# A fused two-layer Perceiver kernel: another slot order in its first attention, and the maximum's row sent by ScalarE

## The chip, the cores and the metric

The kernel runs on one core of a Trainium2 chip. The core has five engines that run on their own and meet at semaphores: TensorE (PE in the rows; its weight loads are the rows PEld), VectorE (DVE), ScalarE (ACT), GpSimd (POOL) and SyncE (SP), which computes nothing and issues DMAs. The metric is the device time of one call in microseconds. Before the change it is 974.68 us, the median of three runs (972.63 to 974.90). The profile is one execution more.

## The reference, cut to what matters

The whole program is two layers, each with a cross attention, a self attention or a scan, and a feed-forward part. The change touches only the very first piece, the cross attention of layer 0, of 256 query tokens over 4096 context tokens with 16 heads of 16 numbers each:

```
q = (x @ Wq)        # 256 x 256, 16 heads of 16
k = (context @ Wk)  # 4096 x 256
v = (context @ Wv)
scores = einsum('bhid,bhjd->bhij', q, k) * 16 ** -0.5
attn = softmax(scores, axis=-1)          # per head 256 x 4096
out = einsum('bhij,bhjd->bhid', attn, v) @ Wo
```

A head's softmax needs each query's maximum over 4096 scores before the first exponential.

## The kernel before, in words

Each head computes its scores twice. The first time they lie with the queries on the partitions, for the maximum: eight **chunks** of 128 queries by 1024 keys (`scores(h, s)`, line 592, two matmuls each), which VectorE reduces one by one (`take_max`, line 1432) and joins after the eighth (`keep_max`, line 1438). TensorE turns the 256 negated maxima into a row (`max_row`, line 608, called M below), VectorE splits the row into a high and a low part (`split_row`, lines 1444 and 1446), and a small DMA (`load_max`, line 337, tile qst from rows) puts both into two rows of the head's query stack qst, so that the second computation subtracts the maximum inside the matmul.

The second time the scores lie with the keys on the partitions: 16 **slots** of 256 keys by 256 queries (`scores_t`, line 600, here T). ScalarE takes the exponential of each (line 1011), and TensorE multiplies four slots at a time with the values (`weigh`, line 617, here W). Weighted sums and the softmax's denominators gather in one PSUM bank for each parity of the head; VectorE copies them out when the head is done (`keep_head`, line 1472), and SP spreads them with eight DMAs (`gather_head`, lines 409 and 410). T runs two slots ahead of W's slot count (AHEAD = 2). A slot waits for the exponential two slots before it, since there are two PSUM banks for it.

The heads overlap: while head h goes through its slots j = 0 to 15, the chunks 6 and 7 of head h+1 and 0 to 5 of head h+2 are computed between them. Where each stands is a table of slots (S_NEXT, S_AFTER), written out by hand and read by both TensorE's and VectorE's programs. M for head h+1 stands at slot 6 (M_AT). Two pairs of PSUM banks take the chunks, so chunk s waits until VectorE has reduced chunk s-2.

SP's program is one fixed order. For each head it is: the row of maxima for the next head, then three DMAs of 256 KB for half a stack of keys (kst, for ten of the heads), three DMAs of 16 KB and one of 14 KB for the queries of the head four later (qst), and the eight DMAs of the head's sums. In the last four heads weights of later parts are loaded between them. `keep_head(h)` waits on the semaphore `o_in` until the sums of all heads before h have landed. T of head h+1 waits at its first slot for the row of maxima (`m_in`); this slot is computed at j = 14 of head h.

One **batch** below is four slots with their two chunks and one W; a head is four batches.

Of the kernel before, what the change touches and what calls it, by code (L numbers as in the profile page):

```python
# [9 lines left out]
F32 = mybir.dt.float32  # L10
# [15 lines left out]
H = 16  # L26
# [3 lines left out]
SLOTS = 16  # L30
# [24 lines left out]
def perceiver_kernel(nc, A, out):  # L55
    ctx = ExitStack()
    with ctx:
        sems = {}

        def S(name):  # L60
            if name not in sems:
                sems[name] = ctx.enter_context(nc.semaphore(name))
            return sems[name]
# [38 lines left out]
        qst = sb("qst", [P, 4, T], F32R, ph1)  # L102
# [36 lines left out]
        mrow = rows[:, :, :].bitcast(F32R)  # L139
# [152 lines left out]
            nc.scalar.copy(dst[:, :, :], bank(b)).then_inc(S("zT_kept"), 1)  # L292


        S_NEXT = {0: 6, 2: 7}
        S_AFTER = {4: 0, 6: 1, 8: 2, 10: 3, 12: 4, 14: 5}
        EARLY = 6
        M_AT = 6
        WEIGHT_BANK = (3, 6, 7)
        AHEAD = 2  # L300

# [32 lines left out]
        def _(sp):  # L334
            def move(to, rows_, done):

                sp.dma_start(to.bitcast(F32), rows_.bitcast(F32)).then_inc(S(done), 16)
# [57 lines left out]
                sp.dma_start(qst[b + 48:b + 62, h % 4, :].bitcast(F32), rows_scratch[2:16, 0:T])\  # L395
                    .then_inc(S(f"q_in{h % 4}"), 16)

            def load_max(h):
                sp.wait_ge(S("mrow_ready"), h + 1)
                b = 64 * (h % 2) + 49  # L400
                move(qst[b:b + 2, h % 4, :], mrow[96:97, :, :], "m_in")

            def gather_head(h):

                sp.wait_ge(S("o_staged"), h + 3)
# [66 lines left out]
                    load(wgg[:, :, :], rows2(A["WgT"]), "rest_in")  # L472
                    load(wgc[:, :, :], rows2(A["WcT"]), "rest_in")

            load_max(0)
            for p in range(PAIRS):
                if p == PAIRS - 2:
                    for n in range(STACKS):
                        sp.wait_ge(S(f"kst_in{n}"), 96 * ((PAIRS - 1 - n) // STACKS + 1))
                load_max(2 * p + 1)  # L480
                if 1 <= p <= PAIRS - STACKS:
                    load_stack(p + STACKS - 1, 1)
                if p + 2 < PAIRS:
                    load_queries(2 * p + 4)
                else:
                    load_weights(3 * (p - PAIRS + 2))
                gather_head(2 * p)
                if p + 2 >= PAIRS:
                    load_weights(3 * (p - PAIRS + 2) + 1)
                if p + 1 < PAIRS:  # L490
                    load_max(2 * p + 2)
                    if p + 2 < PAIRS:

                        if p + STACKS < PAIRS:
                            sp.wait_ge(S("st_full"), 2 * SLOTS * (p + 1))
                            load_stack(p + STACKS, 0)
                        load_queries(2 * p + 5)
                    else:
                        load_weights(2)
                gather_head(2 * p + 1)  # L500
# [30 lines left out]
        def _(pe):  # L531
# [43 lines left out]
            for n in range(16):  # L575
                s = n % 2
# [28 lines left out]
            def max_row(h):  # L605

                for t in range(TT):
                    last = nc.tensor.matmul(bank(6 + h % 2)[96:97, t * P:(t + 1) * P], mx[:, h % 2, t:t + 1], ident[:, :],
                                            start=True, stop=True)
                last.then_inc(S("mrow_full"), 1)  # L610
# [11 lines left out]
            def pair(p):  # L622
                for i in range(2 * SLOTS):
                    par, j = divmod(i, SLOTS)
                    h = 2 * p + par
                    g, s = (h + 1, S_NEXT[j]) if j in S_NEXT else (h + 2, S_AFTER[j]) if j in S_AFTER else (H, 0)
                    if g < H:
                        if g % 2 == 0 and s == 0:

                            pe.wait_ge(S(f"kst_in{g // 2 % STACKS}"), 96 * (g // 2 // STACKS + 1))  # L630
                        if s == 0:
                            pe.wait_ge(S(f"q_in{g % 4}"), 64 * (g // 4 + 1))
                        pe.wait_ge(S("s_free"), 8 * g + s + 1)
                        scores(g, s)
                    if j == M_AT and h + 1 < H:
                        pe.wait_ge(S("m_ready"), h + 2)
                        pe.wait_ge(S("mrow_ready"), h + 1)
                        pe.wait_ge(S("o_staged"), h + 2)
                        max_row(h + 1)
                    n = 2 * SLOTS * p + i + AHEAD  # L640
                    if n < SLOTS * H:
                        slot_t(n)
                    if j % BATCH == BATCH - 1:
                        if j < BATCH:
                            pe.wait_ge(S("o_staged"), h + 1)
                        pe.wait_ge(S("exp_done"), 2 * SLOTS * p + i + 3)
                        for k in range(j - BATCH + 1, j + 1):
                            weigh(p, par, k)

            def slot_t(n):  # L650
                h, j = divmod(n, SLOTS)
                if j == 0:
                    pe.wait_ge(S("m_in"), 16 * (h + 1))
                pe.wait_ge(S("exp_done"), n + 1)
                scores_t(h, j)
# [86 lines left out]
            for n in range(2):  # L742
                for k in range(2):
                    b = (4 + k if n == 0 else 6 + k)
# [193 lines left out]
        def _(act):  # L938
# [64 lines left out]
                nc.scalar.copy(AMT[:, g % 2, :, :], bank(4 + g % 2)).then_inc(S("AMT_kept"), 1)  # L1003


            for p in range(PAIRS):
                for i in range(2 * SLOTS):
                    act.wait_ge(S("st_full"), p * 32 + i + 1)

                    act.wait_ge(S("pv_done"), p * 32 + (i + 1))  # L1010
                    nc.scalar.activation(prob[:, i % BUFS, :], bank(4 + i % 2), ACT.Exp, scale=HD ** -0.5)\  # L1011
                        .then_inc(S("exp_done"), 1)

            def copy(to, frm, waits, done):
                for name, v in waits:
# [12 lines left out]
            for n in range(2):  # L1028
                for k in range(2):
                    b = (4 + k if n == 0 else 6 + k)  # L1030
# [48 lines left out]
            for n in range(8):  # L1079
                t, h = divmod(n, 4)  # L1080
# [215 lines left out]
        def _(dve):  # L1296
# [86 lines left out]
            f = lambda v: v.rearrange("p d j -> p (d j)")  # L1383
# [65 lines left out]
            def slots(p, first, after, last_pair=False):  # L1449

                for i in range(first, after):
                    par, j = divmod(i, SLOTS)
                    if j in S_NEXT and not (last_pair and par == 1):
                        s = S_NEXT[j]
                        dve.wait_ge(S("s_full"), p * 16 + (8 * (par + 1) + s + 1))
                        take_max(s, (par + 1) % 2)
                        if s == 7:
                            keep_max((par + 1) % 2, p * 2 + (par + 1))
                    if j in S_AFTER and not last_pair:
                        s = S_AFTER[j]  # L1460
                        dve.wait_ge(S("s_full"), p * 16 + (8 * (par + 2) + s + 1))
                        take_max(s, par)
                    if j == M_AT + 1 and not (last_pair and par == 1):
                        split_row(p * 2 + (par + 1), (par + 1) % 2)
                    if i == SLOTS + LATE - 1:
                        keep_head(p * 2, 0)

# [6 lines left out]
            for h, n in ((0, 8), (1, EARLY)):  # L1474
# [3 lines left out]
                if h == 0:  # L1478
# [1 line left out]

                    dve.wait_ge(S("K_out"), 17 * 16)
                    split_row(0, 0)
            LATE = 3
            slots(0, 0, LATE)
            with dve.Fori(0, PAIRS - 1) as p:
                slots(p, LATE, 2 * SLOTS)
# [394 lines left out]
```

## Time and profile before

| | |
|---|---|
| median of 3 runs | 974.68 us |
| the profiled execution | 971.58 us |
| its span, first to last instruction | 969.8 us |
| first attention: first T to last T | 215.2 to 455.1 us |
| PE busy in the span | 635.1 us (65%) |
| DVE busy | 663.5 us (68%) |
| ACT busy | 443.7 us (46%) |
| PE busy from 280 to 320 us | 37.52 of 40 us, granted clock 1.00 |
| DVE busy from 280 to 320 us | 28.52 of 40 us |
| ACT busy from 280 to 320 us | 22.50 of 40 us |

The profile's span is cut by stage: the first attention is about a quarter of it, and engines that bound other stages say nothing here. The table's last three lines are a stretch inside the stage. A row of the timeline gives the start in us, the time that the merged instructions cover, the engine, the line, the operation, the tiles, the count, and in brackets the idle time ahead of it with what ended it. A merged row's time reaches to the end of its last matmul, which the next row overlaps; so the time that TensorE's work takes is read from start to start.

### The profile page before, as it was taken

How to read it: one execution, taken by the hardware profiler on the slowest of the kernel's cores; microseconds unless marked ns; L12 is line 12 of the kernel's file. 1: busy time of each engine (PE TensorE's matmuls, PEld its weight loads, DVE VectorE, ACT ScalarE, POOL GpSimd, SP SyncE). 2: the span in 40 equal slices, each digit the busy share in tenths (PEclk: the TensorE clock that was granted, in tenths of full speed). 3: DMA queues.
4: the chain of work that ended last, by engine and by line, in shares of the span. 5: the costliest groups of instructions: out<-in, count | busy, mean ns of one | idle time of the engine just before them, and what ended most of it. 6: DMA issues, size and time to landing. Idle time of an engine off the chain costs nothing.

```text
span 969.8 us, 12037 instructions
## 1 busy us (share of the span) xinstructions
PE 635.1 (65%) x3994; PEld 419.0 (43%) x3994; DVE 663.5 (68%) x1417; ACT 443.7 (46%) x746; POOL 241.2 (25%) x183
## 2 busy tenths in 40 slices
PE   5766401189999998997482237755558076747998
PEld 2355301146555555554241123322235074637997
DVE  3889957876776676762278642999996954236776
ACT  2368546615555555556013014545547330235664
POOL 3055625500000000000153400003330300007996
PEclk9978755559999999999585556878769589768999
DMA  8000591050646455233710120000000009500000
GB/s 200 10 23 3 66 121 25 3 66 9 72 52 76 59 68 68 36 128 109 256 24 0 41 90 1 0 0 1 0 0 1 0 3 415 253 0 1 2 1 12
DMA packets 33866, 55.68 MB, mean 57 GB/s; under 512 B 13416, under 2 KB 28520, under 8 KB 31600
## 3 DMA queue, kind: packets, MB, share of 16 engines
q1 hardware_dynamic: 33808, 54.94, 26.6%
q8 instruction: 32, 0.52, 0.2%
q14 instruction: 26, 0.21, 0.1%
HBM read 38.90 MB, written 1.31 MB: 41 GB/s over the span
## 4 chain that ended last, share of the span: by engine, by line
DVE 27%; PE 12%; ACT 4%; issue 4%; POOL 3%; DVEq 0%; ACTq 0%; POOLq 0%
DVE y L1640 6%; DVE EB L1682 3%; POOL prod L1250 3%; PE PS L805 2%; DVE m L1644 2%; DVE h_part L1788 2%; DVE euc L1804 2%; DVE zT L1646 2%; ACT h_part L1017 1%; DVE hw L1805 1%; PE PS L816 1%; DVE euc L1803 1%; PE PS L695 1%; PE PS L862 1%; PE PS L902 1%
## 5 line engine op out<-in xcount | busy, mean ns | idle before, releaser
L1432 DVE TENSOR_REDUCE mxp<-PS 128x1 f32<-128x1024 f32 x128 | 150.9, 1220 | 67.0 <-PE PS L592 67.0
L1011 ACT ACTIVATE prob<-PS 128x512 f32<-128x512 f32 x256 | 139.0, 595 | 100.2 <-PE PS L600 96.7
L600 PE MATMUL PS<-qst,kst 128*128 128x256 f32 x512 | 99.5, 307 | 15.5 <-DMA qst<-rows 11.7
L600 PEld LDWEIGHTS PS<-qst,kst 128*128 128x128 f32 x512 | 77.1, 192 | 53.3 <-ACT prob L1011 28.3
L592 PE MATMUL PS<-kst,qst 128*128 128x512 f32 x256 | 94.4, 456 | 1.5 <-DVE mxp L1432 1.5
L581 PE MATMUL PS<-UV 128*16 128x16 f32 x512 | 16.2, 185 | 96.7 <-POOL UV L1221 59.9
L1640 DVE MAX8 y<-Asc 128x8 f32<-128x64 f32 x512 | 65.6, 211 | 15.5 <-ACT Asc L1073 15.2
L1267 POOL TENSOR_TENSOR AM<-AM,EB 128x4096 f32<-128x4096 f32 x4 | 35.5, 8866 | 150.5 <-ACT EB L1098 150.5
L617 PE MATMUL PS<-prob,vst 128*17 128x256 f32 x1024 | 69.1, 388 | 0.9 <-ACT prob L1011 0.9
L1237 POOL MEMSET wraw<- 64x512 f32 x1 | 0.5, 519 | 275.2 <-DVE zT L1497 275.2
L902 PE MATMUL PS<-z_part,gu_part 128*128 128x256 f32 x432 | 61.9, 295 | 5.8 <-POOL gu_part L1277 5.6
L902 PEld LDWEIGHTS PS<-z_part,gu_part 128*128 128x128 f32 x432 | 56.1, 198 | 7.0 <-issue 6.3
L581 PEld LDWEIGHTS PS<-UV 128*16 128x16 f32 x512 | 14.6, 101 | 100.4 <-POOL UV L1221 63.3
L592 PEld LDWEIGHTS PS<-kst,qst 128*128 128x128 f32 x256 | 42.7, 205 | 33.4 <-issue 17.5
L816 PE MATMUL PS<-k1T,wout 128*128 128x512 f32 x64 | 40.6, 721 | 16.6 <-ACT Asc L1073 16.6
L816 PE MATMUL PS<-k1T,wo 128*128 128x512 f32 x64 | 38.7, 690 | 18.2 <-ACT Asc L1073 16.6
L1073 ACT ACTIVATE Asc<-PS 128x512 f32<-128x512 f32 x64 | 36.3, 595 | 28.1 <-PE PS L818 28.1
L1277 POOL TENSOR_TENSOR gu_part<-gup,gu_part 128x512 fp32r<-128x512 f32 x32 | 46.9, 1466 | 3.4 <-ACT gu_part L1017 3.2
L286 PE MATMUL PS<-ident,z 128*128 128x128 f32 x32 | 8.4, 414 | 57.1 <-DVEq L1579 19.8
L540 PE MATMUL PS<-ctxT,wk 128*128 128x512 f32 x64 | 31.6, 657 | 14.0 <-DMA ctxT<-in_ctxT_dram 9.9
L1682 DVE SCALAR_TENSOR_TENSOR EB<-Asc,m,EB 128x4096 f32<-128x4096 f32 x8 | 35.9, 4485 | 6.4 <-ACT EB L1082 6.1
L1082 ACT ACTIVATE EB<-Asc,small 128x4096 f32<-128x4096 f32 x8 | 29.6, 3698 | 19.9 <-DVE small L1676 19.9
(340 smaller groups left out, 1324.8 us busy)
## 6 DMA issues: line engine op xcount, KB each, us to landing
kst<-k_hi SPq DMA_DIRECT2D x32, 256.0 KB, 6.5
gup<-in_gupT_dram SPq DMA_DIRECT2D x4, 2048.0 KB, 24.1
kst<-k_lo SPq DMA_DIRECT2D x16, 256.0 KB, 8.6
down<-in_downT_dram SPq DMA_DIRECT2D x4, 1024.0 KB, 26.0
ctxn<-in_ctx_dram SPq DMA_DIRECT2D x1, 3072.0 KB, 11.0
ctxT<-in_ctxT_dram SPq DMA_DIRECT2D x4, 512.0 KB, 6.2
opart<-ostage SPq DMA_DIRECT2D x128, 16.0 KB, 2.1
ctxT<-in_ctxT_dram SPq DMA_DIRECT2D x1, 2048.0 KB, 12.4
```

The lines of the kernel that those rows point to most:

```text
L592: last = nc.tensor.matmul(bank(2 * (s % 2) + u), qst[:, h % 4, t * P:(t + 1) * P], kst[:, h // 2 % STACKS, c * 1024 + u * 512:c * 1024 + ( ...
L600: last = nc.tensor.matmul(bank(4 + j % 2)[:, u * T:(u + 1) * T], kst[:, h // 2 % STACKS, (2 * j + u) * P:(2 * j + u + 1) * P], qst[:, h % ...
L617: last = nc.tensor.matmul(bank(6 + par)[b:b + HD + 1, 0:T], vst[:, kt, p * 2 + par, :], prob[:, j % BUFS, u * T:(u + 1) * T], start=(kt < ...
L816: nc.tensor.matmul(bank(c % 4), q1[h][:, t * P:(t + 1) * P], k1T[:, c * 512:(c + 1) * 512], start=True, stop=False)
L902: last = nc.tensor.matmul(bank(n % 3)[:, g * T:(g + 1) * T], gu_part[:, n % 3, wp, k, g * I:(g + 1) * I], z_part[:, zp, k, :], start=(k + ...
L1011: nc.scalar.activation(prob[:, i % BUFS, :], bank(4 + i % 2), ACT.Exp, scale=HD ** -0.5)\
L1073: nc.scalar.activation(Asc[:, n % 3, c * 512:(c + 1) * 512], bank(c % 4), ACT.Copy, scale=32 ** -0.5)\
L1267: nc.gpsimd.tensor_tensor(AM[:, :], AM[:, :], EB[:, n % 2, :], ALU.add).then_inc(S("E_added"), 1)
L1277: nc.gpsimd.tensor_tensor(parts[:, 1], gu_of(n), parts[:, 0].bitcast(F32), ALU.subtract)\
L1432: nc.vector.reduce_max(mxp[:, n, s:s + 1], PS[:, 2 * (s % 2):2 * (s % 2) + 2, :].rearrange("p a b -> p (a b)"), AX).then_inc(S("s_free"), 1)
L1640: last = nc.vector.max(cand[:, 8 * c:8 * c + 8], a[:, PART * c:PART * (c + 1)])
L1682: link(stt(EB[:, s, :], Asc[:, n % 3, :], m8[:, s, TOP - 1:TOP], EB[:, s, :], ALU.is_ge, ALU.mult, accum_out=small[:, 68 + s:69 + s]))
```

## The change

The chunks no longer stand alone at every second slot but in twos: 6 and 7 of the next head at slot 1, and 0 and 1, 2 and 3, 4 and 5 of the head after it at slots 5, 9 and 13. Inside a slot, T is issued before M and the chunks. M stands at slot 5 ahead of the slot's chunks, and VectorE splits its row ahead of their reductions. VectorE copies a finished head's sums (`keep_head`) before it reduces the chunks 6 and 7 (LATE = 1 instead of 3). The row of maxima leaves SP's queue: ScalarE issues its DMA behind the exponential of slot 9 (M_OUT), after a wait for the row and one for the head's queries.

```diff
-        S_NEXT = {0: 6, 2: 7}
-        S_AFTER = {4: 0, 6: 1, 8: 2, 10: 3, 12: 4, 14: 5}
+        S_NEXT = {1: (6, 7)}
+        S_AFTER = {5: (0, 1), 9: (2, 3), 13: (4, 5)}
         EARLY = 6
-        M_AT = 6
+        M_AT = 5
+        M_OUT = 9
...
-            def load_max(h):
-                sp.wait_ge(S("mrow_ready"), h + 1)
-                b = 64 * (h % 2) + 49
-                move(qst[b:b + 2, h % 4, :], mrow[96:97, :, :], "m_in")
...
-            load_max(0)
             for p in range(PAIRS):
...
-                load_max(2 * p + 1)
...
-                    load_max(2 * p + 2)
...
+                    n = 2 * SLOTS * p + i + AHEAD
+                    if n < SLOTS * H:
+                        slot_t(n)
+                    if j == M_AT and h + 1 < H:
+                        pe.wait_ge(S("m_ready"), h + 2)
+                        pe.wait_ge(S("mrow_ready"), h + 1)
+                        pe.wait_ge(S("o_staged"), h + 2)
+                        max_row(h + 1)
...
+            def send_max(h):
+
+                act.wait_ge(S("mrow_ready"), h + 1)
+                act.wait_ge(S(f"q_in{h % 4}"), 64 * (h // 4 + 1))
+                act.dma_start(qst[64 * (h % 2) + 49:64 * (h % 2) + 51, h % 4, :].bitcast(F32), mrow[96:97, :, :].bitcast(F32))\
+                    .then_inc(S("m_in"), 16)
+
+            send_max(0)
...
+                    h, j = 2 * p + i // SLOTS, i % SLOTS
+                    if j == M_OUT and h + 1 < H:
+                        send_max(h + 1)
...
-            LATE = 3
+            LATE = 1
```

TensorE's program for two batches in the middle of the stage, the first without M and the second with it, before the change (names as above: kst with qst at line 592 is a chunk, qst with kst at line 600 is two T, ident with mx is M, prob with vst is W):

```order
L592 MATMUL PS<-kst,qst 128x512 x2
L600 MATMUL PS<-qst,kst 128x256 x4
L592 MATMUL PS<-kst,qst 128x512 x2
L600 MATMUL PS<-qst,kst 128x256 x4
L617 MATMUL PS<-prob,vst 17x256 x8
L592 MATMUL PS<-kst,qst 128x512 x2
L600 MATMUL PS<-qst,kst 128x256 x4
L592 MATMUL PS<-kst,qst 128x512 x2
L608 MATMUL PS<-ident,mx 1x128 x2
L600 MATMUL PS<-qst,kst 128x256 x4
L617 MATMUL PS<-prob,vst 17x256 x8
```

The same two batches after the change, where the lines stand seven lower in number (585 for a chunk, 593 for T, 601 for M, 610 for W):

```order
L593 MATMUL PS<-qst,kst 128x256 x4
L585 MATMUL PS<-kst,qst 128x512 x4
L593 MATMUL PS<-qst,kst 128x256 x4
L610 MATMUL PS<-prob,vst 17x256 x8
L593 MATMUL PS<-qst,kst 128x256 x4
L601 MATMUL PS<-ident,mx 1x128 x2
L585 MATMUL PS<-kst,qst 128x512 x4
L593 MATMUL PS<-qst,kst 128x256 x4
L610 MATMUL PS<-prob,vst 17x256 x8
```

Between the two groups of T there now stand two chunks instead of one, and M has moved ahead of the chunks 0 and 1.

SP's program for one head before the change (kst are keys, q_scratch queries, opart the sums, and the row of maxima is qst from rows):

```order
L337 DMA qst<-rows 2x1x256
L337 DMA kst<-k_hi 16x4096 x2
L337 DMA kst<-k_lo 16x4096
L337 DMA qst<-q_scratch 16x256 x3
L395 DMA qst<-rows_scratch 14x256
L409 DMA opart<-ostage 16x256
L410 DMA opart<-ostage 16x1x256
```

The last two rows stand four times there. ScalarE's program after the change, from the start of the stage (line 1012 is the exponential, 1003 the DMA of the row):

```order
L1003 DMA qst<-rows 2x1x256
L1012 ACT_TABLE_LOAD
L1012 ACTIVATE prob<-PS 128x512 x10
L1003 DMA qst<-rows 2x1x256
L1012 ACTIVATE prob<-PS 128x512 x16
L1003 DMA qst<-rows 2x1x256
```

The row of maxima is gone from SP's order and stands once per 16 exponentials in ScalarE's. What else SP issues is unchanged and in the same order.

VectorE's program around the end of a head, after the change (1436 reduces a chunk, 1474 copies the sums, 1442 joins the maxima, 1448 and 1450 split the row):

```order
L1436 TENSOR_REDUCE mxp<-PS 128x1
L1472 ISA
L1473 ISA
L1474 COPY ostage<-PS 113x256
L1460 REGISTER_ALU
L1436 TENSOR_REDUCE mxp<-PS 128x1
L1460 REGISTER_ALU
L1436 TENSOR_REDUCE mxp<-PS 128x1
L1441 ISA
L1442 TENSOR_REDUCE mx<-mxp 128x2
L1448 CAST rows<-PS 1x256
```

Before, the copy stood behind both reductions and the join; now it stands ahead of all three.

## Rows read from the trace of the kernel before

**Rows 1.** Timeline, TensorE, two batches: start us, us, engine, line, operation, tiles, count, idle.

```profile
262.80 0.73 PE L592 MATMUL PS<-kst,qst 128*128 128x512 f32 x2
263.37 0.64 PE L600 MATMUL PS<-qst,kst 128*128 128x256 f32 x4
263.84 0.63 PE L592 MATMUL PS<-kst,qst 128*128 128x512 f32 x2
264.45 0.30 PEld L600 LDWEIGHTS PS<-qst,kst 128*128 128x128 f32 x2 [0.41 <-ACT prob L1011]
265.38 1.06 PE L617 MATMUL PS<-prob,vst 128*17 128x256 f32 x16
266.37 0.73 PE L592 MATMUL PS<-kst,qst 128*128 128x512 f32 x2
...
267.42 0.62 PE L592 MATMUL PS<-kst,qst 128*128 128x512 f32 x2
...
267.97 0.60 PE L608 MATMUL PS<-ident,mx 128*1 128x128 f32 x4
268.50 0.73 PE L600 MATMUL PS<-qst,kst 128*128 128x256 f32 x4
...
269.17 1.06 PE L617 MATMUL PS<-prob,vst 128*17 128x256 f32 x16
...
270.15 0.73 PE L592 MATMUL PS<-kst,qst 128*128 128x512 f32 x2
```

**Rows 2.** Timeline, VectorE, the same stretch.

```profile
263.57 2.35 DVE L1432 TENSOR_REDUCE mxp<-PS 128x1 f32<-128x1024 f32 x2 [1.79 <-PE PS L592]
...
265.96 0.16 DVE L1438 TENSOR_REDUCE mx<-mxp 128x2 f32<-128x8 f32 x1
266.16 0.43 DVE L1472 COPY ostage<-PS 113x256 f32<-113x256 f32 x1
...
269.99 0.43 DVE L1446 TENSOR_TENSOR rows<-PS,rows 1x256 fp32r<-1x256 f32 x1
```

**Rows 3.** Timeline, TensorE, where T waits for the row of maxima.

```profile
261.15 0.73 PE L600 MATMUL PS<-qst,kst 128*128 128x256 f32 x4 [0.82 <-DMA qst<-rows]
...
429.42 0.74 PE L600 MATMUL PS<-qst,kst 128*128 128x256 f32 x4 [1.89 <-DMA qst<-rows]
...
430.08 1.82 PE L617 MATMUL PS<-prob,vst 128*17 128x256 f32 x16
```

**Rows 4.** Timeline, SP's queue, one head, from one row of maxima to the next.

```profile
259.46 0.62 SPq L337 DMA_DIRECT2D qst<-rows  x1
260.12 1.17 SPq L337 DMA_DIRECT2D kst<-k_hi  x2
...
263.06 5.62 SPq L337 DMA_DIRECT2D qst<-q_scratch  x3
...
269.17 0.51 SPq L409 DMA_DIRECT2D opart<-ostage  x1
...
274.16 0.62 SPq L337 DMA_DIRECT2D qst<-rows  x1
```

**Rows 5.** Timeline, SP's queue, first load of keys, and the row ending the tenth.

```profile
245.41 1.17 SPq L337 DMA_DIRECT2D kst<-k_hi  x2
...
397.13 0.62 SPq L337 DMA_DIRECT2D qst<-rows  x1
```

**Rows 6.** Timeline, TensorE: the first instruction of head 1, of 12 and of 14.

```profile
233.27 0.73 PE L592 MATMUL PS<-kst,qst 128*128 128x512 f32 x2
...
400.47 0.73 PE L592 MATMUL PS<-kst,qst 128*128 128x512 f32 x2
...
431.83 1.22 PE L592 MATMUL PS<-kst,qst 128*128 128x512 f32 x2
```

**Rows 7.** DMA issues: tiles, queue, count, KB each, median us from issue to landing.

```profile
opart<-ostage SPq DMA_DIRECT2D x128, 16.0 KB, 2.1
```

**Rows 8.** Timeline, TensorE: second batch and last batch of head 14.

```profile
436.08 0.73 PE L600 MATMUL PS<-qst,kst 128*128 128x256 f32 x4
...
445.37 0.73 PE L600 MATMUL PS<-qst,kst 128*128 128x256 f32 x4
```

More of the change, by code:

```diff
@@ L625, in pair @@
                     h = 2 * p + par
-                    g, s = (h + 1, S_NEXT[j]) if j in S_NEXT else (h + 2, S_AFTER[j]) if j in S_AFTER else (H, 0)
-                    if g < H:
+                    n = 2 * SLOTS * p + i + AHEAD
[6 more added lines that the diff above has]
+                        max_row(h + 1)
+                    g, chunks = (h + 1, S_NEXT[j]) if j in S_NEXT else (h + 2, S_AFTER.get(j, ()))
+                    for s in chunks if g < H else ():
                         if g % 2 == 0 and s == 0:
@@ L634, in pair @@
                         scores(g, s)
[L635 to L642, printed above, removed]
                     if j % BATCH == BATCH - 1:
@@ L1452, in slots @@
                     par, j = divmod(i, SLOTS)
-                    if j in S_NEXT and not (last_pair and par == 1):
-                        s = S_NEXT[j]
+                    if j == M_AT and not (last_pair and par == 1):
+                        split_row(p * 2 + (par + 1), (par + 1) % 2)
+                    for s in S_NEXT.get(j, ()) if not (last_pair and par == 1) else ():
                         dve.wait_ge(S("s_full"), p * 16 + (8 * (par + 1) + s + 1))
@@ L1458, in slots @@
                             keep_max((par + 1) % 2, p * 2 + (par + 1))
-                    if j in S_AFTER and not last_pair:
-                        s = S_AFTER[j]
+                    for s in S_AFTER.get(j, ()) if not last_pair else ():
                         dve.wait_ge(S("s_full"), p * 16 + (8 * (par + 2) + s + 1))
                         take_max(s, par)
-                    if j == M_AT + 1 and not (last_pair and par == 1):
-                        split_row(p * 2 + (par + 1), (par + 1) % 2)
                     if i == SLOTS + LATE - 1:
```

## The prediction

> **What bounds the kernel now.** The chain that ended last says little of this stage, so I read it from the timeline. First TensorE's row of instructions in one head, from start to start; then VectorE's and ScalarE's beside it; then SP's queue over the whole stage; last the first rows of heads, to see the period that comes out.
>
> A batch without M has one chunk in 0.57 us (262.80 to 263.37), two T in 0.47, one chunk in 0.61, two T in 0.93 and W in 0.99: 3.57 us [rows 1]. The second two T are slower than the first because each waits for an exponential: their weight load has 0.41 us of idle time ended by ScalarE. Only one chunk stands between the two groups of T, and that is shorter than ScalarE's way from one to the other. In the batch with M this cover is long enough: two T take 0.67 us there and the batch 3.78 [rows 1]. A head of free-running TensorE is thus 3 x 3.57 + 3.78 = 14.5 us.
>
> The measured period is longer. Head 1 starts at 233.27 and head 12 at 400.47: 167.2 us for eleven heads, 15.2 each [rows 6]. The difference is the wait for the row of maxima: 0.82 us of it in one head, 1.89 in another [rows 3]. Why it is late shows in SP's queue, which has no gap in it: keys at 260.12, three loads of queries that hold the queue for 5.62 us behind those keys, sums from 269.17, and only then the row of maxima at 274.16 [rows 4]. From the first load of keys at 245.41 to the row at 397.13 behind the tenth cycle there are 151.7 us, 15.2 per head [rows 5], the same as TensorE's period. So between head 1 and head 12 the bound is SP's queue, handed on to TensorE through the row of maxima; from head 12 on it is TensorE with its waits for ScalarE. ScalarE itself is busy for little more than half of the time, VectorE for about 10.9 us in a head: 4 x 2.35, 0.16, 0.43 and twice 0.43 [rows 2].
>
> **The slot order.** With two chunks between the groups of T the exponentials are done before they are asked for. A batch becomes two T 0.47, two chunks, two T 0.67, W 0.99. Two chunks in a row aren't in a row of the steady part; two single ones would cost 1.14, and as one changeover to T falls away I take 1.04 (0.95 to 1.14). Batch: 3.17 us. M adds its 0.53 [rows 1], and T ahead of M instead of a chunk costs 0.67 instead of 0.47, so that batch has 3.90. A free head is 3 x 3.17 + 3.90 = 13.4 us, 1.1 less than before.
>
> **M moved ahead, to slot 5.** M needs the join of the maxima of the chunks 6 and 7, which now start at 0.47 us of the head. VectorE starts 0.77 behind a chunk's start, takes 2.35 for two and 0.20 to join [rows 1, 2]: ready at 3.8. TensorE gets there at 3.17 + 0.67 = 3.84. The wait is zero but so is the slack: what delays VectorE at the head's start now delays M, the chunks and T behind it one for one. Before, M stood almost half a batch later. The split of the row (0.9 us) now lies ahead of chunks 0 and 1 on VectorE. Its reductions end at about 7.8 us of the head; the chunk that needs the second one's bank is due at about 8.1. Cost nothing.
>
> **The copy of the sums moved ahead.** `keep_head` now stands in front of the reductions of 6 and 7 and waits for the sums of the head before to have landed. It costs 0.43 [rows 2] in a gap of 1.2 us before the first reduction can start, so nothing, if the sums are there. It may start up to 0.8 us into the head. Before it ran at 3.4 us of the head (266.16 against 262.80), so the sums' deadline comes 2.6 us earlier, while the queue that brings them is the full one.
>
> **The row's DMA from SP to ScalarE.** SP loses 0.62 + 0.04 us per head [rows 4]. On ScalarE it stands behind the exponential of slot 9, sent at 6.5 to 7 us of the head, when the row (ready at about 5.4) waits already; it is needed at about 11.5. Before, T went on 1.7 us after the DMA's start (259.46 to 261.15 [rows 3, 4]), so it is about 3 us early and the waits of [rows 3] go. Issuing may hold ScalarE's sequencer 0.6 us, as it held SP's, once per head; the next exponential is due 0.5 us later or more, so I cost it at nothing; without that cover it is at most 0.6 us x 15 heads = 9. The Trainium skill (DMA: Bandwidth & Descriptors, Issuing engines are not separate DMA queues) says that DMAs of several issuers run on the same 16 engines and that a second issuer only saves the sequencer's time of issue; by it the gain on SP is this 0.66 us and no more, the figure that I use from the rows.
>
> **What is late next.** Not TensorE: its free head is 13.4, while SP's cycle without the row is (151.7 - 9 x 0.66) / 10 = 14.6 us [rows 5]; the shortest one is 14.04 (260.12 to 274.16, [rows 4]). SP now delays through the sums: `keep_head` waits for them, VectorE for it, M for VectorE. So heads go at SP's pace again, only without the row in it.
>
> **The sum.** Head 0: T stands ahead of the chunk while the exponential's table loads, and the clock is low; about 0.8 us lost, 0.7 won in its other batches. Head 1 starts at 233.2 as before. The first load of keys waits for the last T of head 1, before 12.1 us into the head (245.41 - 233.27 [rows 5, 6]), now 3.17 + 3.90 + 3.17 + 0.67 = 10.9: 244.1. Ten cycles of together 145.8 end at 389.9. Their last sums land 1.5 us later (2.1 from issue [rows 7] less the issue's 0.6) and may be 0.8 late: head 12 starts at 390.6 instead of 400.47, 9.9 us gained. Heads 12 and 13 took 431.83 - 400.47 = 31.4 [rows 6], with the wait of 1.89 and a W behind it of 1.75 instead of 0.99 [rows 3]; now 2 x 13.4: 4.6 gained. Head 14 has no chunks after its first: 445.37 - 431.83 = 13.5 [rows 6, 8], now 3.17 + 3 x 3.10 (the batches from 436.08 on [rows 8]): 1.1 gained. Head 15 and all behind it is as before. Together 15.6 us. The profiled execution, 971.58, becomes 956; it is 3.1 under the median of 974.68, so the median becomes 959.1.
>
> **The rivals.**
> A, TensorE's pace: if SP's cycle is shorter than 14.6 without the row, or the sums have more slack than I count, head 12 starts as early as 233.2 + 11 x 13.4 = 380.7, another 9.9 us: 949. With all cycles at 14.04 it is 953.5. For it: the spread of the cycles; against: ten in a row had 15.2.
>
> B, the row's DMA still costs the way that SP's DMAs take, only on another queue: SP's cycle stays 15.2, head 12 starts at 244.1 + 151.7 + 0.7 = 396.5, and 9.7 us are left: 965. Or ScalarE's sequencer is held by 2.5 us as SP's is (5.62 for three loads, [rows 4]): T waits for about 1 us in each head, 13.4 becomes 14.4, which hides under SP's 14.6 but costs 3 us in heads 12 to 14: 962. The skill's same page (Queues, rings and completion order) says that SP and ScalarE have rings of their own but no descriptor generator of their own; that speaks for B.
>
> C, the slow one: ScalarE's DMA stands behind the whole backlog of keys. Its sequencer then stops in the middle of the exponentials. SP itself is held from 260.12 to 263.06 and 2.5 more for the first queries, 5.4 us [rows 4]. T of slot 12 has about 1.6 us of slack to the exponential of slot 10, so TensorE loses 3.8: 13.4 + 3.8 = 17.2 per head against 15.2, 20 us over ten heads, less the 5.7 of heads 12 to 14: 989. It decides against the change from a hold of about 3.5 us per head. Against it: keys are issued around the head's end and are through at 7 to 8 us of the next head, just when the row is sent.
>
> D, nothing: the gain is given back by waits of VectorE for sums that are later than I count. From 2 us more per head on, nothing is left.
>
> **How the numbers follow.** My forecast, SP's pace without the row (954 to 963): 0.52. A (946 to 954): 0.16. B (962 to 970): 0.18. C 0.07, D 0.07. A measurement of this kernel can tell 0.3%, 2.9 us, from no change. Forecast, A and B all lie below 971.8, so faster is 0.86; D is the same, 0.06 with a little of it slower; slower 0.08. The range of 8 in 10 takes in most of A and B: 949 to 968.
>
> **What would show it.** Right: two T behind two chunks with no idle time ended by ScalarE; batches of 3.1 to 3.2 us; no wait for the row of maxima; heads 12 and 13 at 13.4 us each; heads 4 to 11 at 14.6, with VectorE's copy of the sums waiting for the DMAs of opart and M waiting for the join. SP's queue without a gap. Wrong: batches still of 3.5 us (the order does nothing); heads at 13.4 throughout (A); exponentials held at the DMA of line 1003 or T waiting for the row (B, C); a lower granted clock between head 2 and head 14, which at fewer than a tenth of the time at half speed would already cost more than the slot order gains.

## The result, and the profile after

The changed kernel takes 958.46 us, the median of four runs (957.17 to 961.26), against 973.65 for the kernel before (971.18 to 974.90, four runs). The ratio is 0.9845, with a 95% interval of 0.9822 to 0.9869: 15.2 us less. The prediction had 959.1 (and 956 for the profiled execution, which took 959.58).

| | before | after |
|---|---|---|
| the profiled execution | 971.58 us | 959.58 us |
| first chunk to the end of zT | 195.52 to 469.62: 274.1 us | 198.04 to 456.06: 258.0 us |
| M of head 1 to M of head 15 | 212.8 us | 199.5 us |
| PE / DVE / ACT busy in the span | 635.1 / 663.5 / 443.7 us | 624.1 / 662.6 / 443.8 us |

zT is what VectorE makes of the last sums, so the second line is the whole stage. It gained 16.1 us. The two profiled executions differ by only 12.0, since the parts around the stage came out differently as well: the first chunk stood 2.5 us later in the one of after, and what follows the stage was longer by some 1.5. That is why the stage is compared from its own first chunk. Times of after that are set against times of before have the 2.52 us taken off where the text says "from the first chunk".

TensorE in two batches of after, the answer to [rows 1]:

```profile
244.07 0.54 PEld L593 LDWEIGHTS PS<-qst,kst 128*128 128x128 f32 x4 [0.42 <-ACT prob L1012]
244.08 0.74 PE L593 MATMUL PS<-qst,kst 128*128 128x256 f32 x4
244.66 1.09 PE L585 MATMUL PS<-kst,qst 128*128 128x512 f32 x4
245.59 0.67 PE L593 MATMUL PS<-qst,kst 128*128 128x256 f32 x4
246.19 1.06 PE L610 MATMUL PS<-prob,vst 128*17 128x256 f32 x16
247.18 0.74 PE L593 MATMUL PS<-qst,kst 128*128 128x256 f32 x4
...
250.28 0.74 PE L593 MATMUL PS<-qst,kst 128*128 128x256 f32 x4
251.03 0.60 PE L601 MATMUL PS<-ident,mx 128*1 128x128 f32 x4
```

Read from start to start: two T 0.58, two chunks 0.93, two T 0.60, W 0.99. That is 3.10 us where it was 3.57. The second pair of T, behind the two chunks, has no idle time any more; what is left of the wait for ScalarE stands ahead of the first pair, overlapped by W: the weight load at 244.07 shows 0.42 us idle, ended by the exponential. From M to M a head that nothing holds takes 13.15 us (237.88 to 251.03).

VectorE and ScalarE in the head that starts there, for [rows 2]:

```profile
247.60 0.41 DVE L1474 COPY ostage<-PS 113x256 f32<-113x256 f32 x1
248.43 2.35 DVE L1436 TENSOR_REDUCE mxp<-PS 128x1 f32<-128x1024 f32 x2 [0.41 <-PE PS L585]
250.81 0.16 DVE L1442 TENSOR_REDUCE mx<-mxp 128x2 f32<-128x8 f32 x1
251.76 0.43 DVE L1448 CAST rows<-PS 1x256 fp32r<-1x256 f32 x1 [0.79 <-PE PS L601]
```

The copy of the sums lies in the gap ahead of the reductions, as predicted, and the join at 250.81 ends 0.06 us before TensorE's M. The slack is really nothing.

```profile
253.02 0.60 ACT L1012 ACTIVATE prob<-PS 128x512 f32<-128x512 f32 x1 [1.11 <-PE PS L593]
253.31 0.57 ACTq L1003 DMA_DIRECT2D qst<-rows  x1
253.51 0.59 ACT L1012 ACTIVATE prob<-PS 128x512 f32<-128x512 f32 x1
```

The row's DMA takes 0.57 us of ScalarE's sequencer, and the exponential at 253.51 starts beside it without idle time of its own. No wait for the row is left in after; [rows 3] have gone.

SP's queue, in the cycle that answers to [rows 4]:

```profile
258.85 1.22 SPq L338 DMA_DIRECT2D kst<-k_hi  x2
260.12 1.70 SPq L338 DMA_DIRECT2D kst<-k_lo  x1
261.86 5.87 SPq L338 DMA_DIRECT2D qst<-q_scratch  x3
267.77 0.41 SPq L396 DMA_DIRECT2D qst<-rows_scratch  x1
...
272.58 0.59 SPq L406 DMA_DIRECT2D opart<-ostage  x1
273.21 1.23 SPq L338 DMA_DIRECT2D kst<-k_hi  x2
```

258.85 to 273.21 is 14.36 us without a gap. The ten cycles reach from 244.85 to 391.67, 146.8 us or 14.7 each: more than TensorE's 13.15. What that does is seen where the last of them hands over to head 12. First SP's queue there:

```profile
391.04 0.59 SPq L406 DMA_DIRECT2D opart<-ostage  x1
391.67 1.50 SPq L338 DMA_DIRECT2D qst<-q_scratch  x3
```

Then VectorE at the copy of the sums, and behind it TensorE at M:

```profile
393.21 0.42 DVE L1474 COPY ostage<-PS 113x256 f32<-113x256 f32 x1 [2.11 <-DMA opart<-ostage]
393.74 2.35 DVE L1436 TENSOR_REDUCE mxp<-PS 128x1 f32<-128x1024 f32 x2
396.12 0.16 DVE L1442 TENSOR_REDUCE mx<-mxp 128x2 f32<-128x8 f32 x1
```

```profile
396.34 0.60 PE L601 MATMUL PS<-ident,mx 128*1 128x128 f32 x4 [1.90 <-DVE mx L1442]
396.87 1.51 PE L585 MATMUL PS<-kst,qst 128*128 128x512 f32 x4
398.18 1.05 PE L593 MATMUL PS<-qst,kst 128*128 128x256 f32 x4
399.16 1.91 PE L610 MATMUL PS<-prob,vst 128*17 128x256 f32 x16
401.00 0.74 PE L593 MATMUL PS<-qst,kst 128*128 128x256 f32 x4
```

SP issues the last part of a head's sums at 391.04. The copy that waits for them starts 2.2 us later. VectorE has waited 2.11 us for them, copies the next head's, reduces two chunks, joins, and TensorE has waited 1.90 us at M. One late DMA passes through three engines. In the view of waits, over the whole first attention (engine, what waited, for what: us in total, times, longest), it is two lines:

```profile
DVE ostage L1474 <- DMA opart<-ostage: 15.0, 9, 2.7
PE PS L601 <- DVE mx L1442: 13.9, 10, 2.5
```

The second line alone would send one to VectorE's reductions. The first, with nearly the same total and count, says what they wait for. (One of the ten waits at M, 1.51 us, is that of head 0, where no sums are under way; nine are left, as many as there are waits for sums.)

### The profile page after: what moved, and what is told of

Its sections match the earlier page's. It is cut to its first block, busy times and chain, and to the rows that moved or that the text cites. A ratio compares the mean times of both kernels' runs of the same rounds, so it can differ in the third digit from the quotient of the medians.

```text
span 957.8 us, 12047 instructions
## 1 busy us (share of the span) xinstructions
PE 624.1 (65%) x3989; PEld 425.8 (44%) x3994; DVE 662.6 (69%) x1417; ACT 443.8 (46%) x746; POOL 244.1 (25%) x183
## 4 chain that ended last, share of the span: by engine, by line
DVE 27%; PE 12%; ACT 4%; issue 4%; POOL 3%; DVEq 0%; ACTq 0%; POOLq 0%
DVE y L1642 6%; DVE EB L1684 3%; POOL prod L1254 3%; PE PS L798 2%; DVE m L1646 2%; DVE h_part L1790 2%; DVE euc L1806 2%; DVE zT L1648 2%; ACT h_part L1021 1%; DVE hw L1807 1%; PE PS L809 1%; DVE euc L1805 1%; PE PS L688 1%; PE PS L855 1%; PE PS L895 1%
## 5 line engine op out<-in xcount | busy, mean ns | idle before, releaser
L593 PE MATMUL PS<-qst,kst 128*128 128x256 f32 x512 | 93.7, 305 | 2.6 <-ACT prob L1012 2.6
L585 PE MATMUL PS<-kst,qst 128*128 128x512 f32 x256 | 81.4, 442 | 1.5 <-DVE mxp L1436 1.5
L574 PEld LDWEIGHTS PS<-UV 128*16 128x16 f32 x512 | 14.7, 101 | 99.9 <-POOL UV L1225 63.5
L585 PEld LDWEIGHTS PS<-kst,qst 128*128 128x128 f32 x256 | 46.2, 206 | 18.7 <-DVE mxp L1436 10.5
L809 PE MATMUL PS<-k1T,wout 128*128 128x512 f32 x64 | 40.6, 721 | 16.9 <-ACT Asc L1077 16.6
L809 PE MATMUL PS<-k1T,wo 128*128 128x512 f32 x64 | 38.7, 690 | 18.4 <-ACT Asc L1077 16.6
L1281 POOL TENSOR_TENSOR gu_part<-gup,gu_part 128x512 fp32r<-128x512 f32 x32 | 47.2, 1474 | 3.3 <-ACT gu_part L1021 3.2
## 6 DMA issues: line engine op xcount, KB each, us to landing
ctxn<-in_ctx_dram SPq DMA_DIRECT2D x1, 3072.0 KB, 10.9
```

The costliest lines, as they stand in the source:

```text
L585: last = nc.tensor.matmul(bank(2 * (s % 2) + u), qst[:, h % 4, t * P:(t + 1) * P], kst[:, h // 2 % STACKS, c * 1024 + u * 512:c * 1024 + ( ...
L593: last = nc.tensor.matmul(bank(4 + j % 2)[:, u * T:(u + 1) * T], kst[:, h // 2 % STACKS, (2 * j + u) * P:(2 * j + u + 1) * P], qst[:, h % ...
L809: nc.tensor.matmul(bank(c % 4), q1[h][:, t * P:(t + 1) * P], k1T[:, c * 512:(c + 1) * 512], start=True, stop=False)
L1281: nc.gpsimd.tensor_tensor(parts[:, 1], gu_of(n), parts[:, 0].bitcast(F32), ALU.subtract)\
```

## The experiments

Four runs each unless said otherwise. "M to M" is the time from the M of head 1 to that of head 15 in the profiled execution; it leaves out head 0 and the tail, which vary on their own.

| kernel | median us | ratio, 95% interval | M to M | waits for DMAs, times |
|---|---|---|---|---|
| before | 973.65 | | 212.8 | T for the row 11.7 us, 10 |
| after | 958.46 | 0.9845, 0.9822 to 0.9869 | 199.5 | the copy for sums 15.0, 9 |
| e1_row_by_sp | 965.49 | 0.9907, 0.9873 to 0.9941 | 204.4 | T for the row 13.7, 9 |
| e2_row_by_act | 962.01 | 0.9881, 0.9851 to 0.9911 | 201.8 | none |
| e3_sums_late | 957.25 | 0.9834, 0.9803 to 0.9864 | 195.7 | the copy for sums 3.6, 4 |
| e4_sums_two_deep | 949.62 | 0.9749, 0.9719 to 0.9780 | 191.8 | T for a load 5.5, 6 |
| e9_sp_one_more | 964.91 (5 runs) | 0.9937, 0.9905 to 0.9969 | 205.2 | the copy for sums 19.5, 9 |
| e6_sums_split | 941.90 | 0.9694, 0.9654 to 0.9735 | 184.8 | none |
| e7_both | 943.94 | 0.9709, 0.9680 to 0.9738 | 185.6 | none |
| e10_split_one_more | 944.82 | 0.9710, 0.9676 to 0.9744 | 186.8 | none |

The ratios stand against runs of the kernel before on the same chip as each (medians 974.71 for e1 to e4, 973.56 for e6 and e7, 972.41 for e9 and e10). These medians of one kernel differ by up to 2.3 us, so a difference from after that is told below in microseconds is uncertain by about as much: e9 is 6.5 us more than after by the medians and 9 by the ratios.

**e1_row_by_sp: the new slot order, the row still in SP's queue.**

```diff
+            def load_max(h):
+                ...                              # as before, in SP's program
-            send_max(h)                          # ScalarE
```

> The changed kernel with the row of maxima back in SP's queue, at its old place. Theory (SP's queue is the bound from head 1 to head 12; the slot order alone does not shorten it): ten cycles of SP take 151 to 153 us again, T waits for the row of maxima in most heads, head 12 starts about 3 us earlier than in the kernel before because the first keys are asked for earlier, heads 12 to 14 give 3 to 4 more: 966 to 969. Rival (TensorE's wait for ScalarE was the bound, and the slot order is what gained): close to the changed kernel, 957 to 961.

Measured: 965.49, 9 us less than before and 7 more than after, half a microsecond under the expected range. The view of its waits has the old one back, and in the same stretch VectorE's copy never waits for the sums:

```profile
PE PS L601 <- DMA qst<-rows: 13.7, 9, 2.0
```

The faster order alone is thus given back in part through the row, because SP's cycle has not become shorter.

**e2_row_by_act: the old slot order, the row sent by ScalarE.**

```diff
-                load_max(h + 1)                  # SP
+                    if j == M_OUT: send_max(h + 1)   # ScalarE, behind the exponential of slot 9
```

> The kernel before, old slot order and old place of the sums' copy, with only the row of maxima sent by ScalarE behind the exponential of slot 9. Theory: SP's cycle falls to 14.6 to 14.7 us, the sums' deadline is the late one of before, so TensorE's own head of 14.5 us decides: head 12 about 7.5 us earlier, heads 12 and 13 2.4 less (no wait for the row), together 10 to 11 us: 962 to 964. Rival (slot order is the gain): 970 to 974. Rival (ScalarE pays for issuing): exponentials late at the DMA, above 974.

Measured: 962.01. The heads lie at 14.45 to 14.50 us from M to M, every one but the last, which has no chunks behind its first (13.55). This is the 14.5 that the prediction summed for a head of the old order that nothing holds. No wait for a DMA is left in the stretch, and the largest of the waits on TensorE's side is the weight load's for the exponential:

```profile
PEld PS L593 <- ACT prob L1012: 21.9, 74, 0.7
```

So each part does something alone, 9 us and 12 us, and together they do 15. They are not additive, since either one meets the next bound: the order alone meets SP's queue, the row's move alone meets TensorE's own pace, and both together meet SP's queue again.

**e3_sums_late: after, with the sums copied where they were before.**

```diff
-        LATE = 1
+        LATE = 3
```

> The changed kernel with the sums copied behind the reductions of the chunks 6 and 7, as before the change (LATE = 3). Theory (heads wait for the sums that land late): M then waits for the copy, but no longer for copy, two reductions and join in a row, so a late landing costs about 2.6 us less once; against it 0.45 us per head in the heads that don't wait (0 to 3, 12, 13). Net 0 to 2 us faster than the changed kernel: 956 to 958.5. Rival (copying ahead of the maxima is a gain in each head): 0.45 x 15 = 6.5 us slower, 965.

Measured: 957.25, an interval of ratios that overlaps that of after for most of its length. The profile shows a trade. The copy now stands right behind the join, and in the view of waits M is released only behind it, in 14 heads:

```profile
PE PS L601 <- DVE ostage L1474: 11.4, 14, 1.7
```

A head that nothing holds takes 13.7 us instead of 13.15, while the wait for landed sums (in the same view) falls from nine times to four:

```profile
DVE ostage L1474 <- DMA opart<-ostage: 3.6, 4, 1.1
```

In the profiled pair e3 is ahead by 3.8 us from M to M, in the timed runs by 1.2, which these runs cannot tell from nothing. Copying the sums ahead of the maxima is neither the gain nor a loss of the change. It would pay 0.55 us a head only where the sums are never late.

**e4_sums_two_deep: after, with one semaphore for the landed sums of even heads and one for odd.**

```diff
-                dve.wait_ge(S("o_in"), h * 128 + 128)
+                # o_in0 / o_in1: the sums of head h-2, which used the same half of ostage, not of h-1
```

> The changed kernel with one semaphore of landed sums for each parity of the head, so that the copy of a head's sums waits for those of the head two before (whose buffer it writes) and not for all earlier ones. Theory (SP's lag reaches TensorE through this wait): no wait of VectorE for landed sums; heads at 13.15 us until the next deadline in SP's queue binds, keys and queries for chunk 0 of heads 13 and 14; head 12 about 9 us earlier than in the changed kernel, and no half clock behind a wait of 2 us: 947 to 951. Rival (TensorE or VectorE binds by itself, the wait for sums is a symptom): within 2 us of 958.5.

Measured: 949.62, 8.8 us less than after. The staging tile has two halves, so a head needs only the sums of two heads before to be gone; the single semaphore asked for the last head's as well. With that taken away VectorE never waits for opart. SP's cycle is still longer than TensorE's head, so the debt comes up elsewhere: T waits in six heads, 5.5 us together. The expectation had named the keys and queries for chunk 0 as the next deadline; no chunk waits for them. One of the six waits, from ScalarE's queue, SP's queue and TensorE:

```profile
346.80 0.56 ACTq L1003 DMA_DIRECT2D qst<-rows  x1
346.92 5.93 SPq L338 DMA_DIRECT2D qst<-q_scratch  x3
353.58 0.74 PE L593 MATMUL PS<-qst,kst 128*128 128x256 f32 x4 [1.12 <-DMA qst<-rows]
```

In the program the first T of a head waits for one DMA only, that of its row (`m_in`). ScalarE issued it at 346.80 and was held for no more than 0.56 us, but T went on 6.8 us later, 0.7 us after SP's hold by the loads of queries behind the keys was over (352.85). All six waits are alike: T goes on 6.0 to 7.2 us after the row's issue and 0.7 to 1.2 us after the end of that hold. In before, at 261.15, it went on 1.7 us after the issue. So the row that ScalarE sends can land late although ScalarE isn't held: here TensorE runs ahead of SP, and the row is sent at the start of SP's hold and not towards its end. What the row waits for on its way these runs do not separate.

**e9_sp_one_more: after, with one more DMA per head in SP's queue that nobody waits for until the stage is over.**

```diff
             def gather_head(h):
+                sp.dma_start(spare[h], rows_scratch[2:16, 0:T]).then_inc(S("spare"), 16)
                 sp.wait_ge(S("o_staged"), h + 3)
...
+            sp.wait_ge(S("spare"), 16 * H)       # behind the stage
```

> The kernel after with one more DMA of 14 KB per head in SP's queue, ahead of the head's eight DMAs of sums; nothing waits for its data until the first attention is over. It holds SP for 0.6 us as such DMAs do in the trace. SP's queue as the bound (through the landed sums): heads 3 to 12 become 0.5 to 0.6 us longer each, 5 to 6 us over ten heads; 963 to 965 against 958.5. TensorE's pace as the bound, or the engines' waits for each other: under 1 us, since the data is wanted by nobody: 958 to 959.5.

e5_sp_one_more was the same kernel without the wait in the last line and was not timed.

Measured: 964.91, 6.5 more than after. In SP's timeline the added DMA holds the queue not 0.6 but 0.81 us to the next start:

```profile
282.68 0.77 SPq L402 DMA_DIRECT2D spare_scratch<-rows_scratch  x1
283.49 0.54 SPq L407 DMA_DIRECT2D opart<-ostage  x1
```

Ten times that is 8.1 us; from the M of head 3 to that of head 13 the profile has 152.6 us against 145.3, 7.3 more. Data that nobody wants delays the kernel nearly one for one, and through the same pair in the view of waits:

```profile
DVE ostage L1477 <- DMA opart<-ostage: 19.5, 9, 3.4
PE PS L604 <- DVE mx L1445: 18.3, 10, 3.2
```

With e10 below, where the same DMA meets a queue with room and costs 2.0 us from M to M, this shows that SP's order of issues sets the pace of after, and not the added traffic.

**e6_sums_split: after, with four of the eight DMAs of the sums issued by ScalarE, in the middle of the next head.**

```diff
-                for g in range(GROUPS):                                          # SP
+                for g in range(0, GROUPS, 2) if h < H - 1 else range(GROUPS):
+            PART_AT = {3: 0, 5: 1, 7: 2, 11: 3}                                   # ScalarE
+                    if j in PART_AT and h >= 1:
+                        gather_part(h - 1, PART_AT[j])
```

> The changed kernel with four of the eight DMAs of a head's sums issued by ScalarE, behind the exponentials of slots 3, 5, 7 and 11 of the next head; the last head's stay with SP. Theory (the bound is SP's time of issue): SP's cycle is about 12.2 us, below TensorE's free head of 13.15, which then holds in all heads; head 12 starts 13 to 14 us earlier than in the changed kernel: 943 to 947. Rival (issuers share what makes the descriptors, so ScalarE is held behind the keys' DMAs as SP's query loads are, 2.5 us): exponentials late behind line 1003's neighbours, ScalarE's DMA rows of 1 to 2.5 us, heads of 14 us and more: 954 or slower.

Measured: 941.90, 16.6 less than after and a little under the expected 943 to 947. The heads lie at 13.14 to 13.48 us throughout, TensorE's own pace, which is the world of rival A reached by other means. SP's timeline has a gap now in every second head, between the last sums and the next keys:

```profile
265.38 0.59 SPq L406 DMA_DIRECT2D opart<-ostage  x1
268.42 1.14 SPq L338 DMA_DIRECT2D kst<-k_hi  x2
```

ScalarE's timeline of the same kernel, under a row of SP's queue, also shows what a DMA on it can cost:

```profile
271.60 5.92 SPq L338 DMA_DIRECT2D qst<-q_scratch  x3
274.64 2.43 ACTq L1018 DMA_DIRECT2D opart<-ostage  x1
274.89 0.59 ACT L1027 ACTIVATE prob<-PS 128x512 f32<-128x512 f32 x1
277.17 0.60 ACT L1027 ACTIVATE prob<-PS 128x512 f32<-128x512 f32 x1 [1.69 <-PE PS L593]
```

The DMA at 274.64 holds ScalarE's sequencer for 2.43 us, while SP's own queue is held by its loads of queries behind the keys (271.60 to 277.52). The next exponential starts 0.10 us after the hold ends, though the profile names T as its releaser, and TensorE's T goes on at 277.82 with 0.1 us lost. So the second half of rival B is real: ScalarE's issue can be held as SP's is. Of the 60 it happened to ten, one in each of the ten heads in which keys are loaded: they took 1.81 to 2.43 us, all inside such a hold of SP, against a median of 0.5. It was short enough for the slack. The Trainium skill (DMA: Bandwidth & Descriptors, Queues, rings and completion order) says that SP and ScalarE each have rings of their own but no descriptor generator of their own; the hold at 274.64 agrees with that, and the short ones beside it show that it costs so much only while large loads are in work.

**e7_both (e6 and e4 together)** and **e10_split_one_more (e6 with the unwanted DMA of e9).** The edits are those shown.

> The sums' DMAs split between SP and ScalarE as in the run before it and the landed sums counted by parity of the head. Theory: with SP below TensorE's pace the two deep count adds nothing, unless the sums sent by ScalarE land too late for the copy one head later: then it is that much faster. 943 to 947. Rival (as for the run before, ScalarE is held): 950 or slower.

> The same extra DMA of 14 KB per head, put into e6_sums_split, in which SP issues four of the eight DMAs of sums and ScalarE the others. If SP's cycle there is some 12.8 us against TensorE's 13.15, as I work out from 14.7 less four issues of about 0.5, the 0.6 us of the extra DMA fit nearly in: 942 to 945. If instead every issue on SP's queue costs the kernel its own time whatever the rest does (the way the DMAs take, not SP's order): 0.6 us per head as in the other kernel, 947 to 951.

Measured: 943.94 and 944.82, both intervals overlapping e6's. Once SP has room, a later deadline for the sums is worth nothing. The DMA that cost 5.7 us from M to M in after costs 2.0 here (184.8 to 186.8): SP's 0.8 us more per head takes up most of the room again.

**e8_first_row_by_act: before, with only the first head's row sent by ScalarE.** One run, to see head 0.

```diff
-            load_max(0)                          # SP
+            send_max(0)                          # ScalarE, before its first head
```

> The kernel before with only the very first row of maxima sent by ScalarE. It asks why head 0 became 1.7 us shorter with the change, where I had expected no difference. Theory: behind this DMA ScalarE loads the exponential's table before the first T is ready, not after it, and T of slot 2 no longer waits 0.74 us for ScalarE; first T to first instruction of head 1 falls from 18.1 us to 17.0 to 17.4. Rival (the slot order shortened head 0): 18.1 as before.

Measured in one run: 974.82, inside the spread of before. From the first T to the first instruction of head 1 there are 15.8 us (216.66 to 232.50) instead of 18.1, more of a gain than expected. T of slot 2 waits no more, which is 0.74 of the 2.3 us. In the rest TensorE's clock rose earlier: 0.58 granted from 215 to 220 us and 1.00 from 220 to 225, against 0.50 and 0.80 in before. One run can't say whether that is the change's doing. The reason to run it was ScalarE's timeline at the first exponential. Of before:

```profile
215.88 1.28 ACT L1011 ACT_TABLE_LOAD   x1 [19.89 <-PE PS L600]
```

And of after:

```profile
211.59 1.19 ACTq L1003 DMA_DIRECT2D qst<-rows  x1
212.87 1.28 ACT L1012 ACT_TABLE_LOAD   x1 [14.36 <-issue]
218.35 1.09 ACT L1012 ACTIVATE prob<-PS 128x512 f32<-128x512 f32 x2 [4.20 <-PE PS L593]
```

In before the load of the exponential's table stands behind the wait for the first scores and so in the path; in after a DMA stands ahead of it, and the load runs behind that, 5.5 us ahead of the first exponential. e8 has the load at 211.84. The closest comparison is e1, which has after's order without the DMA on ScalarE: its load stands behind the first scores, and T of slot 2 waits 1.59 us for ScalarE where after has 0.26.

## Why the prediction was right, and where its terms were off

The mechanism was the forecast's: the row's wait goes, TensorE's head gets shorter, SP's cycle without the row becomes the bound, and it is handed on through the landed sums, VectorE's copy and M. The total came out within a microsecond of the forecast, partly because misses cancelled. The sum gave the stage's gain, 15.6 us against 16.1 measured, and was passed on as the gain of the whole; the profiled execution gained 12.0 and lies 3.6 us over its forecast, and that the medians differ by 15.2 is luck in part, since what lies around the stage varies by some microseconds. Term by term, from the first chunk:

- **The batch** was summed as 3.17 us, with 1.04 for two chunks; it has 3.10, with 0.93 for the chunks, just below the lower bound of 0.95. T behind chunks took 0.60, not 0.67. A free head is 13.15, not 13.4. This changed nothing in heads 3 to 12, which SP sets; it counts only in the free heads.
- **M without slack**: right. Idle time of 0.21 us on the weight load ahead of M in the free heads, ended by VectorE.
- **The row on ScalarE costs nothing**: right in after. 0.57 us of sequencer, no exponential later, no T waiting for it. It rests on when the row is sent, as e4 shows: there T waited for it in six heads.
- **Head 0, "as before"**: wrong by 1.75 us. The sum set 0.8 lost against 0.7 won; head 1 came 1.75 earlier. The step that failed is the first: I let T wait for the table load as in before, and did not see that the row's DMA, now on ScalarE, would draw the load ahead of the wait. The loss itself was well sized: in e1, without that DMA, T waits 1.59 us where before has 0.74. In after it waits 0.26. How much of the head this decides isn't settled, since the clock rises in this head at a time of its own: M of head 1 stands 26.7 us behind the first chunk in after, and between 24.1 and 26.7 in the kernels built on it, e1 with its longer wait at 26.4.
- **First keys of the cycle**: 10.8 us into head 1, against 10.9. Right.
- **Ten cycles**: 146.8 us, against 145.8. The queue lost 4.9 us for nine rows, 0.54 each where 0.66 was summed; the cycles without the row were not just the old ones less the row, and ranged from 14.00 to 15.37. In the later ones single small DMAs held the queue longer: the last one of the queries 1.33 us at 355.10 and 1.63 at 370.16, against 0.41 in the cycle shown.
- **Head 12** starts 12.4 us earlier (at 390.60), against 9.9. It starts 1.1 us ahead of the end of the ten cycles, where the sum had it 0.7 behind: the wait for their sums lies in head 12, at M, and not ahead of it. With M's 1.90 us counted ahead of the head, as the sum did, it is 10.5.
- **Heads 12 and 13**: 4.6 us predicted, 1.6 measured (390.60 to 420.36 is 29.8), or 3.5 with the 1.90 taken out. The mis-sized step is "now 2 x 13.4": it left out that wait and what it does to the clock. Without the wait the two heads have 27.9 us, 1.6 more than twice 13.15. Behind it TensorE's granted clock fell from its full 2.4 GHz (1.00 in the rows) towards 1.2, and the two chunks, two T and W from 396.87 to 401.00 took 4.1 us; the same work took 2.6 in the free head (251.56 to 254.13). The stretches around it, with the length, the busy time of PE, PEld, DVE, ACT and POOL and their counts, the granted clock, the DMA engines' share and GB/s:

```profile
390.00:396.00 6.00, 4.45 (x48) 2.83 (x36) 3.79 (x4) 3.79 (x8) 0.00 (x0) 1.00 0.13 28
396.00:400.00 4.00, 3.66 (x21) 2.36 (x25) 3.12 (x6) 1.09 (x2) 0.00 (x0) 0.69 0.14 28
400.00:406.00 6.00, 6.00 (x51) 4.06 (x44) 3.36 (x4) 3.26 (x6) 0.00 (x0) 0.92 0.65 241
```

- **Head 14**: 1.1 predicted, 1.14 measured (420.36 to 432.76 is 12.40).
- **The tail, "as before"**: 0.95 us shorter. Of it, the last sums landed 7.0 us after their copy began (444.89 to 451.87) instead of 7.9. SP takes equally long to issue them in both; their median from issue to landing is 2.9 us instead of 3.9. They stand 1.5 us behind a row of weight loads of 128 KB each in after and 0.8 in before, but I didn't test whether that made the difference.

Of the rivals, A (TensorE's pace at once) fell because the sums had no more slack than counted; e4 and e6 show that this pace was there to be had, in part and in full, 9 and 17 us away. B's first half, SP's cycle kept at 15.2, fell: the row's DMA left SP's queue, and the cycle has 14.7. B's second half and C name a hold that exists (2.43 us in e6) and leave out a late landing that exists too (e4). In after neither costs anything. The row is sent while SP is still held by its loads of queries behind the keys (at 294.35 in a hold from 290.54 to 296.09), but behind the first head the issues took 0.56 to 0.60 us and no T waited for the row. D fell: M's waits for sums, 12.4 us in nine heads, gave back a part of the gain and not all.

## What to carry to other kernels

Where two engines have nearly the same period, the wait line of the profile names the hand-over, not the bound: sum up the queue that never shows a gap (here SP's, issue by issue) and compare its cycle with the period. A queue that issues DMAs is a resource like an engine; taking 1 DMA of 16 out of it alone was worth 12 us here, where the new order of TensorE's work alone was worth 9, and an unwanted DMA put into it is a cheap test of whether it is the bound. Two changes that each relieve a different bound are not to be added up.

## What was not expected of the hardware

Issuing a DMA on ScalarE can hold its instruction stream for up to 2.43 us where large loads are in work, at a median of 0.5 (e6). A small DMA whose issue held ScalarE for only 0.56 us can still be the last thing that T waits for, 6.0 to 7.2 us later (e4), against 1.7 at 261.15 in before.

A DMA issued ahead of the first exponential moved the 1.28 us table load out of the path. The Trainium skill (ScalarE: Activation LUTs, What ACT_TABLE_LOAD costs) gives 1283 ns for it, and the trace agrees with 1.28. The same page (Step-by-step: what each stage is for) has the load placed right before the function that needs it; here what stood ahead of it decided whether that was in front of a wait or behind one.

A stalled TensorE can lose its clock, but the length of the stall did not tell when. In after the granted clock fell behind waits of 2.50 and 1.90 us and stayed at 1.00 behind 1.71. In e9 it stayed at 1.00 behind waits of 2.00 and 3.22 us, the longest of all, and fell behind 1.95, 2.05 and 2.30. Three stretches of e9:

```profile
309.00:313.00 4.00, 3.86 (x33) 2.64 (x34) 3.15 (x5) 1.29 (x3) 0.00 (x0) 1.00 0.65 66
339.00:343.00 4.00, 3.64 (x16) 2.44 (x20) 2.57 (x6) 0.34 (x1) 0.00 (x0) 0.59 0.65 70
371.00:375.00 4.00, 3.90 (x33) 2.67 (x34) 3.15 (x5) 1.32 (x3) 0.00 (x0) 1.00 0.62 66
```

The columns are those of the last rows. The stretches begin at the M behind waits of 2.00, 2.30 and 3.22 us. What a wait costs in clock (1.6 us in all behind the 1.90) therefore stays a risk and not a term that I could put into a sum.
